# A state-space stage on one core: the sum-of-squares matmul moved into the output projection, and VectorE's and GpSimd's work put in another order

## What was changed

The one-column matmul goes from the head of the output projection to a place before its last quarter. On VectorE each `mix` comes right behind its `decays`, ahead of work on chunks before, and `next_taps` come between a `variance` and its `add_output`. On GpSimd a `root` comes behind the `squares` of the next chunk. No instruction is added or taken away, and the waits of each function stay as they are.

```diff
@@ def output(j): TensorE
 
-                    pe.wait_ge(sq_d, 3 * (CH * s + j + 1))
-                    pe.matmul(py[:, j % 2, 0, 0:1], ysq[:, 0, :], ones[:], start=True, stop=True).then_inc(ssq, 1)
                     if j == 0 and b == 0:
                         pe.wait_ge(loo_d, MG * (g + 1))
...
                     pe.wait_ge(zl_d, CH * s + j + 1)
                     for m in range(MG):
+                        if m == MG - 1:
+                            pe.wait_ge(sq_d, 3 * (CH * s + j + 1))
+                            pe.matmul(py[:, j % 2, 0, 0:1], ysq[:, 0, :], ones[:], start=True, stop=True).then_inc(ssq, 1)
                         last = matmul3(pe, pt[:, j % 2, :], both(z, slice(None), j % 2, m), both(wo, slice(None), m), m == 0, m == MG - 1)
                     last.then_inc(outp, 1)
@@ step: VectorE
                 decays(g, b, 1)
+                mix(1)
                 y_and_z(0)
                 state(0)
                 low_z(0)
-                mix(1)
+                decays(g, b, 2)
                 next_taps(0)
-                decays(g, b, 2)
+                mix(2)
                 next_taps(1)
                 y_and_z(1)
                 state(1)
                 low_z(1)
-                mix(2)
+                decays(g, b, 3)
+                mix(3)
                 variance(0)
+                next_taps(2)
                 add_output(0)
-                next_taps(2)
-                decays(g, b, 3)
                 y_and_z(2)
                 state(2)
                 low_z(2)
-                mix(3)
                 variance(1)
+                next_taps(3)
                 add_output(1)
-                next_taps(3)
                 next_taps(4)
                 y_and_z(3)
                 low_z(3)
@@ step: GpSimd
                 weigh_x(2)
-                root(0)
                 squares(1)
                 decay_state(2)
+                root(0)
                 scale_c(3)
                 split(X + 1 if b == 0 else GT + 1)
+                squares(2)
                 root(1)
-                squares(2)
                 split(X + 2 if b == 0 else GT + 2)
                 split(X + 3 if b == 0 else GT + 3)
+                squares(3)
                 root(2)
-                squares(3)
                 root(3)
```

## The program it belongs to

```python
for each step t:
    state = state * dA_t + dtx_t * B_t
    y_t   = state . C_t
y   = y + x * D
var = mean(yg * yg)                  # yg: y in 8 groups of 512 channels
yn  = yg * rsqrt(var + EPS) * norm_weight * silu(gate)
out = einsum('bli,di->bld', yn, out_proj_w)
```

## Baseline

| | before |
|---|---|
| median of 3 runs | 1809.26 us (1807.28 to 1811.29) |
| span of the profiled execution | 1801.2 us |
| its own time | not recorded apart from the three runs |
| TensorE busy | 1597.8 us (89%) |
| VectorE busy | 1159.3 us (64%) |
| GpSimd busy | 830.0 us (46%) |
| ScalarE busy | 639.9 us (36%) |

### Its profile

One profiled execution on the slowest core, in us unless ns is written; L12 is line 12 of the kernel. 1 busy time (PEld: TensorE's weight loads), 2 busy tenths in 40 slices (PEclk: granted clock), 3 DMA queues, 4 the chain that ended last, 5 costly groups with the idle time before them and its releaser, 6 DMA issues. The chain is left out here.

```text
span 1801.2 us, 26749 instructions
## 1 busy us (share of the span) xinstructions
PE 1597.8 (89%) x8908; PEld 1207.2 (67%) x8908; DVE 1159.3 (64%) x1898; ACT 639.9 (36%) x1130; POOL 830.0 (46%) x650
## 2 busy tenths in 40 slices
PE   4789999999999999999996999999958877889698
PEld 3677777777777777777774888878846543444387
DVE  5797878978789787887875423223257766775132
ACT  4323333334333343333320312212223416776431
POOL 3167565665665655766545422322335412332332
PEclk8899999999999999999998999999978988999899
DMA  3332323323223132332311312212113533442241
GB/s 114 96 106 97 97 89 100 110 66 127 85 96 116 64 118 81 105 108 78 100 59 44 138 59 88 88 58 88 47 70 133 193 95 106 141 148 84 96 140 48
DMA packets 79030, 174.56 MB, mean 97 GB/s; under 512 B 11604, under 2 KB 25620, under 8 KB 78568
## 3 DMA queue, kind: packets, MB, share of 16 engines
q1 hardware_dynamic: 78952, 173.59, 29.5%
HBM read 153.62 MB, written 23.94 MB: 99 GB/s over the span
## 5 line engine op out<-in xcount | busy, mean ns | idle before, releaser
L922 DVE SCALAR_TENSOR_TENSOR ss_cv<-ss_pp,ss_cpar,ss_cv 128x511 f32<-128x511 f32 (+2 forms) x288 | 213.2, 745 | 11.5 <-ACT ss_cv L779 4.7
L942 DVE TENSOR_TENSOR_SCAN ss_Lm<-ss_daz,ss_id 128x1024 f32<-128x1024 f32 x64 | 169.7, 2651 | 0.0
L71 PE MATMUL ss_pp<-xT,wx 128*128 128x512 f32 x384 | 152.5, 397 | 4.8 <-PEq L60 3.8
L1975 DVE CUSTOM_DVE_ANT_0 at_junk<-at_p,at_mask 128x128 bf16<-128x128 f32 (+3 forms) x256 | 113.2, 483 | 64.0 <-PE at_p L1756 53.1
L72 PE MATMUL ss_pp<-xT,wx 128*128 128x512 f32 x384 | 150.3, 391 | 0.0
L73 PE MATMUL ss_pp<-xT,wx 128*128 128x512 f32 x384 | 150.1, 391 | 0.0
L1098 POOL TENSOR_TENSOR ss_CD<-ss_din,ss_Cc 128x1024 f32<-128x1024 f32 x48 | 144.5, 3010 | 0.0
L1123 POOL TENSOR_TENSOR ss_rstd<-ss_var,ss_half 128x1 f32<-128x1 f32 x64 | 35.2, 549 | 202.4 <-DVE ss_var L1006 202.4
L1305 POOL TENSOR_TENSOR mo_sgc<-mo_sgl,mo_comb 128x512 f32<-128x512 f32 x40 | 52.6, 1315 | 152.8 <-ACT mo_sgl L1281 95.2
L703 PE MATMUL ss_py<-ss_M,ss_xdt 128*64 128x128 f32 x1024 | 103.0, 282 | 17.1 <-DVE ss_M L962 16.5
L1864 ACT ACTIVATE at_PT<-at_p 128x512 f32<-128x512 f32 (+3 forms) x256 | 98.0, 434 | 47.6 <-PE at_p L1775 45.4
(11 more groups left out here) (293 smaller groups left out, 4264.0 us busy)
## 6 DMA issues: line engine op xcount, KB each, us to landing
ss_daz<-daz_dram SPq DMA_DIRECT2D x64, 512.0 KB, 3.8
ss_stage<-w_pieces SPq DMA_DIRECT2D x102, 256.0 KB, 2.8
ss_din<-din_dram SPq DMA_DIRECT2D x48, 512.0 KB, 5.4
mo_comb<-comb_dram SPq DMA_DIRECT2D x20, 512.0 KB, 4.3
mo_gu_in<-w_gu SPq DMA_DIRECT2D x19, 512.0 KB, 5.3
at_QS<-q_stack SPq DMA_DIRECT2D x16, 384.0 KB, 4.9
at_KS<-k_stack SPq DMA_DIRECT2D x16, 384.0 KB, 7.9
mo_dn_in<-w_dn SPq DMA_DIRECT2D x20, 256.0 KB, 4.6
```

The source lines that it names most:

```text
L71: pe.matmul(out, lhs[0], rhs[0], start=start, stop=False)
L922: dve.scalar_tensor_tensor(cv[:, m % 2, i:], pp[:, m % 2, :L - i], cpar[:, m, KC - 1 - i:KC - i], cv[:, m % 2, i:], ALU.mult, ALU.add).the ...
L942: dve.tensor_tensor_scan(Lm[:, j % 2, :], daz[:, j % 2, :], id8[:].rearrange("p h t -> p (h t)"), 0.0, ALU.mult, ALU.add).then_inc(scan, 1)
L1975: dve.tensor_tensor_reduce(junk[:, n % 2, 0:c], p1[:, n % 3, 0:c], mask[:, L - c:L], 1.0, NEG, ALU.add, ALU.max, mx[:, w % 2, i, h:h + 1]) ...
```

## Forecast, written ahead of the run

The prediction took TensorE to be the limit in the state-space stage, with at most 66.9 us of named idle to win. 65 us of grown stall + 8 - 67 gave +6 us on 1809 us: about 1815 us, between 1792 and 1836.

## Timing with the edit

Run time went up by 1.6%.

The changed kernel takes 1838.96 us (1834.61 to 1840.67, 4 runs) against 1809.32 us: slower, with a ratio of 1.0161 (95% interval 1.0142 to 1.0179). Its profiled execution took 1834.61 us, with a span of 1832.8 us.

What follows compares the result with a forecast made beforehand.

Steps and rivals of the forecast that it cites:

- The stall: TensorE's wait before the third block of chunk matmuls for the first variance: from 0.85 to mean 4.05 us, 65 us over 16 steps.
- the scan: The fourth scan on VectorE, now ahead of the first variance: 2.59 us more for TensorE's wait in each step.
- the second product's: VectorE's second product, now ahead of y: 1.21 us less the idle time before y, so 1.06 or 0.13 us more wait.
- The wait that was to stay for output additions: TensorE's wait for VectorE's output additions: about 0.5 us left in a step, 8 us in all.
- The 67 us that were counted as replaced: TensorE's named idle in the state-space stage: sums of squares 33.6 us, output additions 16.8, decay products 16.5; 66.9 together.
- the sum: Net change of TensorE's waits in the state-space stage: 65 + 8 - 67 = +6 us.
- the sum's last line: 65 + 8 - 67 = +6 us on 1809 us, about 1815 us: waits gather in one place rather than vanish.
- The other side of the prediction: New stall only 2.6 us a step, output additions never late: 42 us replace 67 us, 1784 us; chance of faster 0.29.

## Looking back

### Why the prediction had the direction and not the size

The prediction was for 1815 us, in a range of 1792 to 1836; measured were 1838.96 us, 3.0 us above its upper end.

- **The main cause.** The change puts VectorE's fourth scan and fourth product ahead of the first variance. The third block of chunk matmuls overwrites the accumulator column which that variance reads, so TensorE waits 3.2 to 3.8 us for it once in each step (56.6 us in 16 steps), and behind the wait its clock is at 1.2 GHz for some microseconds, which makes it busy 25.4 us longer in the stage (834.29 to 859.70 us). With the variance alone put back ahead of the scan, the changed kernel took 1767.36 us, 2.3% less than the kernel before (1807.64 us, run beside it).
- **The stall was forecast, and about its size.** The prediction found the wait in a line that the diff does not touch and gave it 65 us; it measured 56.6 us. Of its two terms the scan took 2.81 us instead of 2.59; the second product's, 0.6 us on average, did not show, since the stall grew from 0.85 to 3.5 us on average, by no more than the scan alone. The wait that was to stay for output additions, 8 us, measured 10.9 us. The 67 us that were counted as replaced are what the new waits replace: those for sums of squares (33.6 us) are gone, those before the chunk matmuls went from 16.5 to 56.6 us, and those for additions from 16.8 to 10.9 us. All named waits went from 69.7 to 74.1 us, +4.4 us, where the sum said +6.
- **The step that failed is the sum's last line**, by which 65 us of waits cost as much as the 67 us that they replace, since "the waits gather in one place rather than vanish". Gathering is what costs. Before, the waits were short (for decay products at most 0.8 us, for sums of squares 1.0 us on average) and the stage ran at a granted clock of 0.99; after, with nearly the same total mostly in 16 long ones, the clock is 0.50 behind the wait, and the term that the sum lacked, 25.4 us of added busy time, is most of the 29.6 us lost. When 13 idle matmuls were laid into each wait, so that TensorE stayed busy while the block came no earlier, the stage's clock was 1.00 and the time 1805.79 us, 33 us below the changed kernel. The Trainium skill has such a case in "TensorE: Matmul & The Clock Gate", section "HAM oscillation — how this bites in real kernels": a long enough wait that recurs in a loop throttles the clock anew in each pass, and the cost is paid each time. The trace agrees: 0.50 behind the wait, 0.96 over the stage.
- **The other side of the prediction did not come about**: it let the scan fall clear of GpSimd's work and the wait be 2.6 us. In all 16 steps the fourth scan ran beside GpSimd's work, in 15 of them in 2.81 us, and the shortest wait was 3.2 us.
- **What the rest of the change is worth.** With the variance put back, everything else of the change stayed and gained 40 us on the kernel before: in that kernel the stage's named waits are 29.7 us instead of 69.7 us. And the late variance alone, put into the kernel before, lost as much as the whole change (1835.6 us). So the moved matmul, the products ahead of y, the additions apart from their variances and GpSimd's new order help together (none was tried alone), and the one misplaced reading of PSUM turns the gain into a loss.

That the clock is what makes the matmuls longer rests on the granted clock and on the kernel whose waits were filled with idle matmuls. That filling gained 33 us, more than the added busy time, lies in part in the medians: between the two profiled executions (1834.61 and 1805.7 us) it gained 28.9 us, and the other three executions of the changed kernel were 4 to 6 us longer than its profiled one. Why they were is open.

### What to carry to other kernels

When instructions of an in-order engine are moved, look at what now stands ahead of every small instruction that frees a buffer; a 0.15 us read of one PSUM column, placed late, held up TensorE for 3.5 us. And nearly the same idle time was dearer here in long pieces than in short ones: before short waits are traded for a long one, add the matmuls that will run at half clock behind it. Where the profile names an operation as what ended a wait, check by its number in the sequence that it is the one waited for; here the small one behind it was.

### What the runs showed of the hardware

- The recurring waits of 3.2 to 3.8 us were each followed by TensorE at 1.2 GHz (0.50 in the 2.8 us behind one of them): in 13 of the 16 steps the first group of matmuls behind the wait already took 0.70 us, and in the other three, with 0.45 us, the clock fell within a microsecond of its start. The recurring waits of up to 1.2 us in the kernel before, and of 1.1 to 1.8 us in the kernel with the variance put back, left the clock at 1.00 until the last step. There shorter waits were followed by the low clock too: in the kernel before, one of 2.2 us, one of 2.8 us and this one of 1.75 us, the last of several close together:

```profile
979.79 0.38 PE L712 MATMUL ss_py<-ss_ones,ss_ysq 128*128 128x1 f32 x2 [1.75 <-POOL ss_ysq L1118]
```

  with the stretch behind it at a granted clock of 0.54:

```profile
980.30:983.70 3.40, 3.40 (x9) 2.71 (x10) 0.07 (x1) 0.00 (x0) 0.55 (x1) 0.54 0.00 0
```

  So the length of a single wait does not tell by itself what the clock will do.
- A scan and GpSimd's work get in each other's way. GpSimd in the changed kernel, the last addition of the squares beside the scan of 462.97 to 465.78, and later with no scan running:

```profile
463.71 2.32 POOL L1119 TENSOR_TENSOR ss_ysq<-ss_ysq 128x128 f32<-128x128 f32 x1
...
476.05 0.46 POOL L1119 TENSOR_TENSOR ss_ysq<-ss_ysq 128x128 f32<-128x128 f32 x1
```

The addition took 2.32 us and ended at 466.03, just behind the scan, instead of 0.46 us; the scan took 2.81 us. Of the 64 scans of the changed kernel's stage, the 25 with no GpSimd instruction beside them took 2.28 or 2.29 us, the other 39 took 2.54 to 3.12 us; in the kernel before, no such addition took over 0.47 us. The Trainium skill has a rule for it in "SBUF — State Buffer", section "SBUF: two separate sides": a VectorE operation with two SBUF inputs and a GpSimd operation that reads SBUF compete for a shared pair of ports, which one of them holds for its whole instruction. The addition that ends just behind the scan agrees with that.
